# First weights on ScalarE, rank masks ahead of later zeros, last down products bank by bank

### What is the reference?

```python
# conditioning: a dense layer and a rank-16 adapter chosen per batch
base_out = jnp.einsum('bti,oi->bto', x, W) + b
lora_h = jnp.einsum('bti,bir->btr', x, lora_As[adapter_mapping])
cond = base_out + 2.0 * jnp.einsum('btr,bro->bto', lora_h, lora_Bs[adapter_mapping])
# feed-forward with 4-bit weights, scales and zeros per group of 128 inputs
w_gu = sc[g_idx] * (wq - (zq + 1)[g_idx])          # 512 x 2*1376
gate, up = split(jnp.einsum('bsh,hf->bsf', cond, w_gu))
h = jax.nn.silu(gate) * up
out = x + jnp.einsum('bsf,fh->bsh', h, w_d)        # w_d like w_gu, 1376 x 512
```

### What does the change do?

The conversions of the first three tiles' gate and up weights move from GpSimd to ScalarE, as an activation with a bias of -16 from a new column of constants; they count on a semaphore of their own. The rounding of x's first quarter moves from ScalarE to VectorE, ahead of the computation of the adapter rows. VectorE prepares the zeros of tiles 3 to 6 after both rank masks and the sum of tile 2 instead of before them. On TensorE the last tile's down products are reordered, and the last output bank is finished and stored in two halves of 256 tokens.

```diff
@@ constants
 C_ONES = 0
-C_BIAS = C_ONES + 2
+C_WEIGHT = C_ONES + 2
+C_BIAS = C_WEIGHT + 1
...
+HALVES = (slice(0, TOKENS // 2), slice(TOKENS // 2, TOKENS))
+
+OUT_PARTS = [(j, slice(0, TOKENS)) for j in OUT_ORDER[:-1]] + [(LAST_BANK, tokens) for tokens in HALVES]
...
+        def gu_made_of(m):
+            return (first_gu_made, m + 1) if m < PREPARED else (gu_made, m + 1 - PREPARED)
+
+        def x_hi_of(k):
+            return (x_hi_made, k) if k else (first_x_hi_made, 1)
@@ sync
-            for i, j in enumerate(OUT_ORDER):
+            for i, (j, tokens) in enumerate(OUT_PARTS):
                 sp.wait_ge(out_made, i + 1)
-                sp.dma_start(outT[j * P:(j + 1) * P, :], x_in[:, j, :]).then_inc(out_stored, 16)
-            sp.wait_ge(out_stored, 16 * KT)
+                sp.dma_start(outT[j * P:(j + 1) * P, tokens], x_in[:, j, tokens]).then_inc(out_stored, 16)
+            sp.wait_ge(out_stored, 16 * len(OUT_PARTS))
@@ gpsimd
             make_ratios()
-            for m in range(PREPARED):
-                gate_up_weights(m)
@@ scalar
-            for k in range(KT):
+            w_high(0)
+            for k in range(1, KT):
                 x_high(k)
                 w_high(k)
+            def first_weights(m):
+                act.wait_ge(gu_summed, m + 1)
+                act.activation(gu_w[:, m, :], gu_sum[:, m, :].bitcast(U8), ACT.Identity, bias=weight_bias
+                               ).then_inc(first_gu_made, 1)
+
             for g in range(LG):
                 take_adapters(g)
             act.wait_ge(columns_loaded, 16)
+            for m in range(PREPARED):
+                first_weights(m)
@@ vector
+            def first_x_high():
+                dve.wait_ge(x_loaded[0], 16)
+                dve.tensor_copy(x_hi[:, 0, :], x_in[:, 0, :]).then_inc(first_x_hi_made, 1)
+
...
+            first_x_high()
             adapter_rows()
...
             prepare_down_zeros(0)
-            prepare_gate_up_zeros(1)
             ranks_masked(0)
             sum_gate_up(2)
             ranks_masked(1)
+            prepare_gate_up_zeros(1)
...
-                    for j in OUT_ORDER:
+                    for j, tokens in OUT_PARTS:
                         dve.wait_ge(down_filled[j], FT)
-                        dve.scalar_tensor_tensor(x_in[:, j, :], down_ps[:, j, :], s_d[:, j, D_GROUPS - 1:],
-                                                 x_in[:, j, :], ALU.mult, ALU.add).then_inc(out_made, 1)
+                        dve.scalar_tensor_tensor(x_in[:, j, tokens], down_ps[:, j, tokens], s_d[:, j, D_GROUPS - 1:],
+                                                 x_in[:, j, tokens], ALU.mult, ALU.add).then_inc(out_made, 1)
@@ tensor
                     down(m - 1, FIRST_HALF)
-                    down_high(m, 0)
+                    for j in FIRST_HALF:
+                        down_high(m, j)
+                    for j in FIRST_HALF:
+                        down_low(m, j)
                     down(m - 1, (1,))
-                    down_low(m, 0)
-                    down(m, (3,))
+                    down(m, (1,))
                     down(m - 1, (2,))
-                    down(m, SECOND_HALF)
+                    down(m, (2,))
```

More of the change, by code:

```diff
@@ L151, in adaln_ffn @@
         ones = columns_sb[:, C_ONES:C_ONES + 2]
+        weight_bias = columns_sb[:, C_WEIGHT:C_WEIGHT + 1]
         bias_col = columns_sb[:, C_BIAS:C_BIAS + KT]
@@ L182, in adaln_ffn @@
         x_hi_made, x_lo_made, wc_hi_made = sem("x_hi_made"), sem("x_lo_made"), sem("wc_hi_made")
-        wc_lo_made = sem("wc_lo_made")
+        wc_lo_made, first_x_hi_made = sem("wc_lo_made"), sem("first_x_hi_made")
         a_turned, a_made = sem("a_turned"), sem("a_made")
@@ L186, in adaln_ffn @@
         cond_filled, y_hi_made, y_lo_made = sem("cond_filled"), sem("y_hi_made"), sem("y_lo_made")
-        gu_summed, gu_made = sem("gu_summed"), sem("gu_made")
+        gu_summed, gu_made, first_gu_made = sem("gu_summed"), sem("gu_made"), sem("first_gu_made")
         d_summed, d_made = sem("d_summed"), sem("d_made")
@@ L494, in form @@
                     y_high(KT - 1)
-                    act.wait_ge(gu_made, PREPARED)
+                    act.wait_ge(first_gu_made, PREPARED)
                     for m in range(FT):
@@ L516, in settle @@
                 dve.wait_ge(dve_step, steps[0])
+            def first_x_high():
+                dve.wait_ge(x_loaded[0], 16)
+                dve.tensor_copy(x_hi[:, 0, :], x_in[:, 0, :]).then_inc(first_x_hi_made, 1)
             def x_low(k):
-                dve.wait_ge(x_hi_made, k + 1)
+                dve.wait_ge(*x_hi_of(k))
                 dve.tensor_tensor(x_lo[:, k, :], x_in[:, k, :], x_hi[:, k, :].bitcast(F32),
@@ L614, in sum_gate_up @@
                 if m >= SUM_SLOTS:
-                    dve.wait_ge(gu_made, m - SUM_SLOTS + 1)
+                    dve.wait_ge(*gu_made_of(m - SUM_SLOTS))
                 dve.tensor_tensor(gu_sum[:, m % SUM_SLOTS, 0:n].rearrange("p (g n) -> p g n", g=GU_GROUPS),
@@ L791, in form @@
                     dve.wait_ge(general_done, FT)
-                    dve.tensor_tensor(x_in[:], x_in[:], down_ps, ALU.add).then_inc(out_made, KT)
+                    dve.tensor_tensor(x_in[:], x_in[:], down_ps, ALU.add).then_inc(out_made, len(OUT_PARTS))
             in_both_forms(dve, form)
@@ L812, in cond_high @@
             def cond_high(k):
-                cond_part(k, wc_hi, x_hi, (wc_hi_made, k + 1), (x_hi_made, k + 1))
+                cond_part(k, wc_hi, x_hi, (wc_hi_made, k + 1), x_hi_of(k))
                 cond_part(k, wc_hi, x_lo, (wc_hi_made, k + 1), (x_lo_made, k + 1))
             def cond_low(k):
-                cond_part(k, wc_lo, x_hi, (wc_lo_made, k + 1), (x_hi_made, k + 1))
+                cond_part(k, wc_lo, x_hi, (wc_lo_made, k + 1), x_hi_of(k))
             def turn_adapters(g):
@@ L862, in gate_up @@
                     if g == 0:
-                        pe.wait_ge(gu_made, m + 1)
+                        pe.wait_ge(*gu_made_of(m))
                     if m == 0:
@@ L1018 @@
     columns = np.ones((P, COLUMNS), np.float32)
+    columns[:, C_WEIGHT] = BIAS
     columns[:, C_BIAS:C_BIAS + KT] = tile_order(a["L0_cond_b"], 0).reshape(KT, P).T
```

### What does the profiler show before the change?

The page is one execution under the profiler, slowest core; times in us unless marked ns, Lnnn a source line. Parts: engine busy times, 40 slices in busy tenths (PEclk is TensorE's granted clock), DMA queues, the critical chain, the costliest instruction groups (busy, mean ns, idle before and its releaser), DMA issues.

```text
span 95.2 us, 1220 instructions; the slowest of 8 cores (94.2 to 95.2 us)
## 1 busy us (share of the span) xinstructions
PE 84.6 (89%) x354; PEld 65.7 (69%) x354; DVE 73.3 (77%) x145; ACT 59.6 (63%) x96; POOL 44.1 (46%) x54
## 2 busy tenths in 40 slices
PE   0049999999799999999999999999999999999930
PEld 0037788878388777778787787868878887768810
DVE  0250887499757997999989998999999877799570
ACT  0451633400077878878879789796978778688200
POOL 1077324044310208995837659474773827248000
PEclk9999999999999999999999999999999999999996
DMA  2979999739997000000000000000000000000064
GB/s 15 297 139 313 273 280 271 214 93 189 214 245 172 0 3 7 0 0 0 0 3 0 0 7 0 0 0 0 0 0 0 3 0 7 0 0 3 0 259 182
DMA packets 4711, 7.60 MB, mean 80 GB/s; under 512 B 1024, under 2 KB 2272, under 8 KB 4704
## 3 DMA queue, kind: packets, MB, share of 16 engines
q1 hardware_dynamic: 3520, 5.35, 21.9%
q10 hardware_dynamic: 864, 1.12, 4.1%
q0 software_dynamic: 320, 1.05, 3.9%
HBM read 6.46 MB, written 1.05 MB: 79 GB/s over the span
## 4 chain that ended last, share of the span: by engine, by line
PE 67%; DMA 15%; DVE 8%; SPq 4%; issue 2%; DVEq 0%
PE psum L873 22%; PE psum L876 21%; DMA q_gu_sb<-q_gu 15%; PE psum L898 10%; PE psum L890 10%; PE psum L851 3%; DVE x_in L736 3%; DVE gu_sum L616 2%; SPq L274 2%; DVE q_gu_sb L600 1%; DVE ranks L630 1%; SPq L248 1%; DVE zw_gu L559 0%; DVE z_gu_sb L565 0%; SPq L253 0%
## 5 line engine op out<-in xcount | busy, mean ns | idle before, releaser
L873 PE MATMUL psum<-y_hi,gu_w 128*128 128x512 f32 (+1 forms) x88 | 35.8, 407 | 0.0
L876 PE MATMUL psum<-y_lo,gu_w 128*128 128x512 f32 (+1 forms) x88 | 34.7, 394 | 0.0
L669 DVE TENSOR_SCALAR psum<-psum,ratios 128x512 f32<-128x512 f32 (+1 forms) x31 | 22.9, 756 | 3.0 <-PE psum L876 2.6
L438 ACT ACTIVATE psum<-psum,ratios 128x512 f32<-128x512 f32 (+1 forms) x33 | 21.4, 668 | 3.7 <-PE psum L876 3.6
L457 ACT ACTIVATE psum<-psum,ratios 128x512 f32<-128x512 f32 x34 | 20.5, 661 | 2.5 <-PE psum L898 2.5
L873 PEld LDWEIGHTS psum<-y_hi,gu_w 128*128 128x128 f32 (+1 forms) x88 | 16.3, 185 | 6.7 <-ACT psum L438 1.2
L876 PEld LDWEIGHTS psum<-y_lo,gu_w 128*128 128x128 f32 (+1 forms) x88 | 16.4, 186 | 3.3
L325 POOL TENSOR_SCALAR gu_w<-gu_sum 128x1024 fp32r<-128x1024 uint8 (+1 forms) x11 | 11.4, 1037 | 15.6 <-DVE gu_sum L616 15.5
L890 PE MATMUL psum<-x_hi,d_w 128*128 128x512 f32 (+1 forms) x44 | 17.2, 395 | 0.0
L898 PE MATMUL psum<-x_lo,d_w 128*128 128x512 f32 (+1 forms) x44 | 17.2, 395 | 0.0
L333 POOL TENSOR_SCALAR d_w<-d_sum 128x512 fp32r<-128x512 uint8 (+1 forms) x11 | 7.0, 632 | 14.3 <-DVE d_sum L624 14.2
(11 more groups left out here) (57 smaller groups left out, 87.3 us busy)
## 6 DMA issues: line engine op xcount, KB each, us to landing
x_in<-xT SPq DMA_DIRECT2D x4, 256.0 KB, 7.5
wc_in<-wcT ACTq DMA_DIRECT2D x4, 256.0 KB, 8.1
outT<-x_in SPq DMA_DIRECT2D x4, 256.0 KB, 2.3
q_gu_sb<-q_gu SPq DMA_DIRECT2D x4, 192.0 KB, 8.6
q_gu_sb<-q_gu SPq DMA_DIRECT2D x2, 304.0 KB, 5.6
q_d_sb<-q_d SPq DMA_DIRECT2D x2, 224.0 KB, 4.9
zw_gu<-z_gu SPq DMA_DIRECT2D x1, 256.0 KB, 13.9
zw_gu<-z_gu SPq DMA_DIRECT2D x1, 192.0 KB, 13.1
```

The lines of the kernel that those rows point to most:

```text
L438: act.activation(gu_ps[0:n, bank, :], gu_ps[0:n, bank, :], ACT.Copy, scale=r_gu[0:n, m, 0, g:g + 1]).then_inc(gu_passed[bank], 1)
L669: dve.tensor_scalar(gu_ps[0:n, bank, :], gu_ps[0:n, bank, :], r_gu[0:n, m, 1, g:g + 1], None, ALU.mult).then_inc(gu_passed[bank], 1)
L873: pe.matmul(out, w, y_hi[:, g, :], start=(g == 0), stop=False, skip_group_check=(g > 0))
L876: pe.matmul(out, w, y_lo[:, g, :], start=False, stop=True, skip_group_check=(g > 0)).then_inc(gu_filled[bank], 1)
```

### How long did it take before?

| | before |
|---|---|
| time, median of 3 runs | 97.67 us (97.31 to 97.68) |
| profiled execution's own time | 97.25 us |
| its span on the slowest core | 95.2 us (cores 94.2 to 95.2) |
| TensorE busy | 84.6 us (89%) |
| VectorE busy | 73.3 us (77%) |
| ScalarE busy | 59.6 us (63%) |
| GpSimd busy | 44.1 us (46%) |

### What was predicted before the run?

TensorE is nearly always busy from 28 us, so that stage's start and what follows its last product count. Gains of 1.1 + 0.3 + 0.4 = 1.8 us off 97.67 give 95.9 us, range 95.1 to 97.2.

### What happened to the run time?

Faster: a run takes 1.2% less time than it did.

The changed kernel takes 96.38 us (median of 4 runs, 96.35 to 96.42) against 97.58 us for the kernel before, measured beside it: a ratio of 0.988 (95% interval 0.986 to 0.990), or 1.2 us less. The forecast was 1.8 us less. The comparisons leave out executions in which one die ran at a lower granted clock.

The account below looks back on a forecast made before the run.

Parts of the forecast that it names:

- the wait that it named first: Before TensorE is nearly always busy from 28 us: its second adapter product, which releases y, waits for VectorE.
- Middle: Adapter products on TensorE: VectorE masks earlier, so the ten adapter records begin at 24.6 instead of 25.73, 1.1 us gained.
- Start: Path to the first weight: without x's first rounding on ScalarE, TensorE starts up to 0.5 us earlier; 0.3 us counted.
- The forecast's way to slower: Adapter gathers leave 1.2 us later, TensorE stalls at the adapters' transposes, nothing gained before y: 98.3 us; chance of slower 0.06.
- End: Last output steps and store: new order frees VectorE before, halved last store begins sooner; 0.4 us gained together.

### Why was the prediction right, and where it was off?

The forecast was 1.8 us less, 95.9 us with 95.1 to 97.2; measured were 1.2 us less, 96.38 against 97.58 us. The direction was right and so was the wait that it named first, but the gain was 0.6 us too high. In a second comparison of the same two kernels, on a chip where the one before had 96.81 us, the whole change gave only 0.70 us, so that the first comparison came this near to 1.8 is partly luck.

**The main cause.** Before the change, VectorE reached the second rank mask late because GpSimd was converting the first weights at the same time. A sum took 1.14 us beside a conversion where the next one took 0.43, and a step of the down zeros 1.02 instead of 0.27. TensorE waited for that mask ahead of the second adapter product. The conversions and the slowed step of the zeros in the trace of before:

```profile
20.04 1.08 POOL L325 TENSOR_SCALAR gu_w<-gu_sum 128x1024 fp32r<-128x1024 uint8 x1 [4.61 <-DVE gu_sum L616]
...
21.48 1.09 POOL L325 TENSOR_SCALAR gu_w<-gu_sum 128x1024 fp32r<-128x1024 uint8 x1 [0.35 <-DVE gu_sum L616]
21.69 1.02 DVE L562 TENSOR_SCALAR z_d_sb<-zw_d 128x256 uint32<-128x256 uint32 x1
```

Handing the three conversions to ScalarE removes this wait, and alone gave 0.36 us on one chip (ratio 0.9963) and 0.64 us on another (0.9934), where the whole change gave 0.70 us (0.9928) side by side. In the trace with the conversions moved and nothing else, the sum takes 0.42 us and the step of the zeros 0.29.

The Trainium skill, page "SBUF — State Buffer", section "SBUF: two separate sides", says that VectorE and GpSimd have one pair of ports in common and that it is "an exclusive lock, not a bandwidth split". The traces agree: the sum that met a GpSimd conversion ended 0.27 us after the conversion did (conversion 20.04 to 21.12, sum 20.25 to 21.39), and the step of the zeros 0.14 us after the next one (22.57 and 22.71), while the same sum beside ScalarE's conversion kept its 0.43 us.

**Middle, 1.1 us forecast.** On the slowest cores of the first comparison the first y came at 25.47 instead of 26.47, so 1.0 us, and the limit was the one that the forecast named, TensorE's own last conditioning products. The conversions and the zeros together, without the rest of the change, gave 0.46 us in the second comparison, so the time shows less than half of the term there. Its split was wrong. It booked 1.3 us of VectorE time for moving the zeros of tiles 3 to 6 behind the masks and 0.7 us for the faster sum, and it left out the step of the down zeros that fell from 1.02 to 0.29. The conversions alone shorten VectorE's way from the second sum to the second mask by 1.4 us (5.01 to 3.57, on cores where it waits for TensorE at neither mask), not 0.7. The move of the zeros alone gave nothing (0.9995), and added to the conversions it gave nothing either (0.9953 against 0.9934). It was not needed, since with the conversions moved alone VectorE already waits 0.33 us for TensorE at the second mask on the slowest core. And while GpSimd still converts the move does harm later: the displaced step then takes 1.16 us, y's low part is late and TensorE idles 0.95 us. The forecast had the zeros run while TensorE does adapter products. They do, but this costs nothing only because the conversions left GpSimd in the same change. Even so VectorE starts y's low part at 26.28, just 0.1 us after y's high part is done at 26.16.

**Start, 0.3 us forecast.** With x's first quarter rounded by VectorE, TensorE was to start up to 0.5 us earlier and stay busy. It started 0.4 us earlier (5.77 against 6.18), but on the slowest core of the first comparison its rank products began no earlier (19.92 against 19.82), since it waited for x's second quarter, landed at 9.99. There the step "and stays busy" failed. Alone this part gave 1.0002, but in that trace TensorE started at 5.81 to 6.61 against 6.16 to 6.65, as ScalarE waited for W's first quarter on seven of eight cores. The start may be worth a part of the 0.24 us between the whole change and the one without start and end. There the slowest cores begin the rank products at 19.69 and 20.19, and the chain of waits of the second does run through the rounding of x; but the intervals overlap and this was not tested further. The forecast's way to slower, adapter gathers that leave 1.2 us later, did not come on the slowest core: x's first quarter had landed by 3.45, and the first gather was issued at 4.84 instead of 5.09. On core 0 of the same trace that quarter came at 4.41 and the first gather was issued at 5.83 instead of 5.04, and the chain that ended last there does run through VectorE's rounding and the gathered rows, with the rank products starting at 20.08. A like chain, through the adapter indices and the gathered rows, ended last on core 3 before the change (20.27), so no stall of a new size came of it.

**End, 0.4 us forecast.** The new order of the last products was to free VectorE earlier, and the last store was to carry half. VectorE's last output step ended 0.91 us after TensorE's last product instead of 0.98: 0.07 us. Alone this part gave 1.0018. The term left out that two half steps of 0.48 us cost more than one of 0.74. VectorE was free in time: an estimate from the end at 91.32 and two steps of 0.48 puts the start of the first half at 90.36, as the bank filled, where before the change the step on the last bank began 0.24 us after (91.60 and 91.36). The two halves spent that again. The smaller store did not land faster either: 2.5 us for 128 KB, 2.4 us for 256 KB.

**The size of the first comparison.** 1.2 us there and 0.7 us in the second comparison is a difference of the kernel before much more than of the kernel after: 97.58 and 96.81 us before, 96.38 and 96.10 us after. Before, y hung on VectorE's chain, which begins when the packed weights land (at 19.04 in the trace of before, 14.4 us after their transfer was issued); after, on TensorE's order. That this explains the difference is not shown, and one trace speaks against it. A kernel that differs from the one before only in its last products and last store ran where the one before had 96.87 us; in its slowest core the weights landed at 19.02 and the first y began at 26.44, as in the trace of before (19.04 and 26.47). The cause of the difference stays open.

### What carries over to other kernels?

When two parts of a change shorten the same wait, price what the next limit leaves of them, here TensorE's program order, and not their sum. A step moved behind the point that it held up must be followed to whoever needs it next: here, moved without the conversions, it stood in front of y's low part and gave all back. Where VectorE's steps take nearly three to four times their usual duration in a trace, look at what GpSimd does at that moment first, before reordering VectorE.

### What did the runs show of the hardware that was not expected?

- ScalarE converts 128x1024 bytes to float in 1.13 to 1.15 us, GpSimd in 1.04 to 1.09. The move does not gain by a faster conversion.
- Choosing the form from a loaded count costs VectorE about 1.0 us of its queue (25.99 to 27.02 with only the zeros moved), booked by the wait as idle time for y_hi.
- An output step on half the tokens takes 0.48 us, 64% of the whole step's 0.74.
- x's first quarter, issued at 0.74, lands by 3.45 us, the second, issued at 2.11, at 9.99 on the same core.
